# ScalarE writes the fp16 high half from the raw image, GpSimd makes the normalised image for the low half

**Trace summary.** The page is one execution under the profiler, slowest core; times in us unless marked ns, Lnnn a source line. Parts: engine busy times, 40 slices in busy tenths (PEclk is TensorE's granted clock), DMA queues, the critical chain, the costliest instruction groups (busy, mean ns, idle before and its releaser), DMA issues. The chain is left out here.

```text
span 669.5 us, 17825 instructions
## 1 busy us (share of the span) xinstructions
PE 543.5 (81%) x7434; PEld 369.2 (55%) x7434; DVE 518.8 (77%) x1393; ACT 372.9 (56%) x564; POOL 158.3 (24%) x99
## 2 busy tenths in 40 slices
PE   0254657588999899989998899889997998899886
PEld 0143545355576566656765666666665675444543
DVE  5657759867889887988799888889898888867532
ACT  4414626563686567854885388637774524455242
POOL 0600400151205220430235021602061200221120
PEclk9996658788999899998999999999999899999889
DMA  6660190174018700790049204940293004201012
GB/s 261 89 227 1 26 275 18 64 128 188 2 32 185 259 2 3 199 295 13 2 159 242 106 2 142 192 174 2 59 204 119 2 6 154 95 32 64 32 63 95
DMA packets 80240, 70.53 MB, mean 105 GB/s; under 512 B 67616, under 2 KB 67616, under 8 KB 80032
## 3 DMA queue, kind: packets, MB, share of 16 engines
q1 hardware_dynamic: 80160, 69.39, 37.0%
HBM read 35.83 MB, written 16.78 MB: 79 GB/s over the span
## 5 line engine op out<-in xcount | busy, mean ns | idle before, releaser
L410 POOL TENSOR_TENSOR x_l<-x,x_h 128x1024 f16<-128x1024 f32 x32 | 68.9, 2154 | 86.1 <-ACT x_h L537 84.8
L428 POOL TENSOR_TENSOR x_l<-xs,x_h 128x1024 f16<-128x1024 f32 (+1 forms) x32 | 69.0, 2171 | 77.3 <-ACT x_h L524 77.3
L529 ACT ACTIVATE x<-x,gshift,gscale 128x1024 f32<-128x1024 f32 x32 | 39.5, 1234 | 57.4 <-DVE gshift L863 57.4
L999 DVE SCALAR_TENSOR_TENSOR pg_l<-ps,pg_h 128x512 f16<-128x512 f32 x64 | 43.7, 683 | 34.2 <-ACT pg_h L477 34.1
L477 ACT ACTIVATE pg_h<-ps 128x512 f16<-128x512 f32 x64 | 37.7, 595 | 52.6 <-PE ps L1234 52.6
L1228 PE MATMUL ps<-wpg_h,x_h 128*128 128x256 f16 x256 | 63.0, 284 | 0.0
L1228 PE MATMUL ps<-wpg_l,x_h 128*128 128x256 f16 x256 | 62.3, 282 | 0.0
L1228 PE MATMUL ps<-x_h,a_h 128*128 128x512 f16 x128 | 49.1, 384 | 6.0 <-DVE a_h L1022 5.9
L404 POOL TENSOR_TENSOR rstd<-gv,minus_half 128x2 f32<-128x2 f32 x16 | 11.2, 698 | 170.8 <-DVE gv L827 170.8
L1228 PE MATMUL ps<-mp_h,x_h 128*128 128x32 f16 x768 | 42.0, 178 | 10.2 <-ACT x_h L524 8.9
L1228 PE MATMUL ps<-rec_h,w2t_h 128*128 128x512 f16 x128 | 49.1, 384 | 0.9 <-DVE x L991 0.6
(11 more groups left out here) (229 smaller groups left out, 1506.2 us busy)
## 6 DMA issues: line engine op xcount, KB each, us to landing
image<-x_dram SPq DMA_DIRECT2D x16, 1024.0 KB, 7.4
xres<-x_dram SPq DMA_DIRECT2D x16, 1024.0 KB, 6.7
out_dram<-pack SPq DMA_DIRECT2D x16, 512.0 KB, 6.2
out_dram<-ob SPq DMA_DIRECT2D x16, 512.0 KB, 4.3
pack<-pack_dram SPq DMA_DIRECT2D x1, 1280.0 KB, 12.0
pack<-pack_dram SPq DMA_DIRECT2D x1, 939.0 KB, 5.3
xt_h<-x_h SPq DMA_TRANSPOSE x16, 5.1
xt_l<-x_l SPq DMA_TRANSPOSE x16, 5.1
```

Source lines behind the costliest of these rows:

```text
L410: nc.gpsimd.tensor_tensor(x1l[:, i, ct, :], x1[:, i, ct, :], x1h[:, i, ct, :], ALU.subtract).then_inc(pool_gn2.sem, 1)
L428: nc.gpsimd.tensor_tensor(xl[:, k, 0:n], xs[:, k, 0:n], xh[:, k, 0:n], ALU.subtract).then_inc(pool_gn1.sem, 1)
L529: nc.scalar.activation(x1[:, i, ct, :], x1[:, i, ct, :], ACT.Identity, bias=gshift2[:, ct:ct + 1], scale=gscale2[:, ct:ct + 1]).then_inc(a ...
L999: nc.vector.scalar_tensor_tensor(pl[:, 2 * j:2 * j + 2, :].rearrange("p t c -> p (t c)"), ps[:, 4 + j % 2, :], S_PHI / (S_XN * S_W), ph[:, ...
```

**Old kernel.**

- time, median of 3: 668.57 us (668.47 to 670.22)
- the profiled execution, its own time: 671.44 us
- its span: 669.5 us
- TensorE busy: 543.5 us, 81%
- VectorE busy: 518.8 us, 77%
- ScalarE busy: 372.9 us, 56%
- GpSimd busy: 158.3 us, 24%

**Task.**

```python
def _gn(v, G=32, eps=1e-05):
    g = v.reshape(B_, G, C_ // G, H_, W_)
    m = jnp.mean(g, axis=(2, 3, 4), keepdims=True)
    s = jnp.var(g, axis=(2, 3, 4), keepdims=True)
    return ((g - m) / jnp.sqrt(s + eps)).reshape(v.shape)
...
x = x + _L0_conv_ref(_gn(x), ...)   # 1x1 conv, three EM rounds (softmax, means, norm), rebuild, relu, 1x1 conv, batch norm
x = x + _L1_conv_ref(_gn(x), ...)   # theta, phi, g as 1x1 convs, (theta phi / N) g, 1x1 conv, batch norm
```

**Modification.** Both normalisations of ScalarE into fp32 are gone. `x_hi` and `x1_hi` now apply scale and shift to the raw image and write fp16 at once. GpSimd applies the same scale and shift to the raw image into an fp32 tile (`xs` as before, and a new single tile `x1n` for x1), and subtracts the high half from that. Waits follow: the next image is loaded after GpSimd's and ScalarE's last reads, and scale and shift are overwritten after both.

```diff
+        x1n = sb("x1n", [P, N])
...
             def x1_lo(c, i):
                 for ct in range(CT):
+                    if ct:
+                        pool.wait_ge(*pool_gn2(c, "x1l0"))
+                    else:
+                        pool.wait_ge(*vec_gn2(c, "gshift"))
+                        if exists(c - 1):
+                            pool.wait_ge(*pool_gn2(c - 1, "x1l1"))
+                    nc.gpsimd.tensor_scalar(x1n[:, :], x1[:, i, ct, :], gscale2[:, ct:ct + 1], gshift2[:, ct:ct + 1],
+                                            ALU.mult, ALU.add).then_inc(pool_gn2.sem, 1)
+                    pool.wait_ge(*pool_gn2(c, f"x1s{ct}"))
                     pool.wait_ge(*act_gn2(c, f"x1h{ct}"))
-                    nc.gpsimd.tensor_tensor(x1l[:, i, ct, :], x1[:, i, ct, :], x1h[:, i, ct, :],
+                    nc.gpsimd.tensor_tensor(x1l[:, i, ct, :], x1n[:, :], x1h[:, i, ct, :],
                                             ALU.subtract).then_inc(pool_gn2.sem, 1)
...
+                        n = N if em else FIRST
+                        pool.wait_ge(*vec_gn1(g, "gshift"))
+                        if exists(g - 1):
+                            pool.wait_ge(*pool_gn1(g - 1, f"xl{k}"))
+                        nc.gpsimd.tensor_scalar(xs[:, k, 0:n], x[:, k, 0:n], gscale1[:, k:k + 1], gshift1[:, k:k + 1],
+                                                ALU.mult, ALU.add).then_inc(pool_gn1.sem, 1)
+                        pool.wait_ge(*pool_gn1(g, f"xs{k}"))
                         pool.wait_ge(*act_xh(g, f"xh{k}"))
...
-            def norm_x(g, k, n=N):
+            def x_hi(g, k, n=N):
                 act.wait_ge(*vec_gn1(g, "gshift"))
                 if exists(g - 1):
+                    act.wait_ge(*pe_em(g - 1, "logits2"))
                     act.wait_ge(*pool_gn1(g - 1, f"xl{k}"))
-                nc.scalar.activation(xs[:, k, 0:n], x[:, k, 0:n], ACT.Identity, bias=gshift1[:, k:k + 1],
-                                     scale=gscale1[:, k:k + 1]).then_inc(act_gn1.sem, 1)
...
-                nc.scalar.activation(xh[:, k, 0:n], xs[:, k, 0:n], ACT.Copy).then_inc(act_xh.sem, 1)
-
-            def norm_x1(c, i, ct):
+                nc.scalar.activation(xh[:, k, 0:n], x[:, k, 0:n], ACT.Identity, bias=gshift1[:, k:k + 1],
+                                     scale=gscale1[:, k:k + 1]).then_inc(act_xh.sem, 1)
...
-                nc.scalar.activation(x1h[:, i, ct, :], x1[:, i, ct, :], ACT.Copy).then_inc(act_gn2.sem, 1)
+                nc.scalar.activation(x1h[:, i, ct, :], x1[:, i, ct, :], ACT.Identity, bias=gshift2[:, ct:ct + 1],
+                                     scale=gscale2[:, ct:ct + 1]).then_inc(act_gn2.sem, 1)
```

More of the change, by code:

```diff
@@ L225, in build @@
         vec_gn1 = steps("vec_gn1", GN_GROUP + ["gscale", "gshift"])
-        pool_gn1 = steps("pool_gn1", ["rstd", "xl0", "xl1", "xl2", "xl3"])
+        pool_gn1 = steps("pool_gn1", ["rstd"] + [f"{n}{k}" for k in range(PC) for n in ("xs", "xl")])
         act_sum = steps("act_sum", [f"sum{k}" for k in range(PC)])
-        act_gn1 = steps("act_gn1", [f"sumsq{k}" for k in range(PC)] + [f"xs{k}" for k in range(PC)])
+        act_gn1 = steps("act_gn1", [f"sumsq{k}" for k in range(PC)])
         act_xh = steps("act_xh", [f"xh{k}" for k in range(PC)])
@@ L259, in build @@
                         + ["gscale", "mshift", "gshift", "sig", "diag", "mres"])
-        pool_gn2 = steps("pool_gn2", ["rstd", "x1l0", "x1l1"])
-        act_gn2 = steps("act_gn2", ["x1s0", "x1h0", "x1s1", "x1h1"])
+        pool_gn2 = steps("pool_gn2", ["rstd", "x1s0", "x1l0", "x1s1", "x1l1"])
+        act_gn2 = steps("act_gn2", ["x1h0", "x1h1"])
         act_l1 = steps("act_l1", ["ph0", "ph1", "ph2", "ph3"])
@@ L361, in slot @@
                 if more:
-                    sp.wait_ge(*act_gn1(t + 1, "xs3"))
+                    sp.wait_ge(*pool_gn1(t + 1, "xs3"))
+                    sp.wait_ge(*act_xh(t + 1, "xh3"))
                     if not exists(t):
@@ L423, in slot @@
                             root_x1(a)
+                        n = N if em else FIRST
[5 more added lines that the diff above has]
+                        pool.wait_ge(*pool_gn1(g, f"xs{k}"))
                         pool.wait_ge(*act_xh(g, f"xh{k}"))
-                        n = N if em else FIRST
                         nc.gpsimd.tensor_tensor(xl[:, k, 0:n], xs[:, k, 0:n], xh[:, k, 0:n],
@@ L509, in sumsq_x, with x1_hi @@
                                      accum_out=sum1[:, k, 1:2]).then_inc(act_gn1.sem, 1)
-            def norm_x(g, k, n=N):
+            def x_hi(g, k, n=N):
                 act.wait_ge(*vec_gn1(g, "gshift"))
                 if exists(g - 1):
+                    act.wait_ge(*pe_em(g - 1, "logits2"))
                     act.wait_ge(*pool_gn1(g - 1, f"xl{k}"))
-                nc.scalar.activation(xs[:, k, 0:n], x[:, k, 0:n], ACT.Identity, bias=gshift1[:, k:k + 1],
-                                     scale=gscale1[:, k:k + 1]).then_inc(act_gn1.sem, 1)
[L519 to L523, removed]
-                nc.scalar.activation(xh[:, k, 0:n], xs[:, k, 0:n], ACT.Copy).then_inc(act_xh.sem, 1)
-            def norm_x1(c, i, ct):
+                nc.scalar.activation(xh[:, k, 0:n], x[:, k, 0:n], ACT.Identity, bias=gshift1[:, k:k + 1],
+                                     scale=gscale1[:, k:k + 1]).then_inc(act_xh.sem, 1)
+            def x1_hi(c, i, ct):
                 act.wait_ge(*vec_gn2(c, "gshift"))
[L529 to L534, removed]
                 if exists(c - PAIR):
                     act.wait_ge(*pe_out(c - PAIR, "fin3"))
-                nc.scalar.activation(x1h[:, i, ct, :], x1[:, i, ct, :], ACT.Copy).then_inc(act_gn2.sem, 1)
+                nc.scalar.activation(x1h[:, i, ct, :], x1[:, i, ct, :], ACT.Identity, bias=gshift2[:, ct:ct + 1],
+                                     scale=gscale2[:, ct:ct + 1]).then_inc(act_gn2.sem, 1)
             def slot(t, em, cv, lp, lq, gn):
@@ L552, in slot @@
                     x1_hi(p, 1, 0)
-                    norm_x1(p, 1, 1)
                     x1_hi(p, 1, 1)
@@ L606, in slot @@
                     for k in range(PC):
-                        norm_x(g, k, FIRST)
                         x_hi(g, k, FIRST)
-                if gn and not first:
-                    norm_x(g, 0)
                 if lp:
@@ L615, in slot @@
                     finish(a - 2, 0, t - 2, 3, 2)
-                if gn and not first:
-                    norm_x(g, 1)
-                    norm_x(g, 2)
                 if cv:
@@ L635, in slot @@
                     x_hi(g, 1)
-                    norm_x(g, 3)
                     x_hi(g, 2)
@@ L645, in slot @@
                     for ct in range(CT):
-                        norm_x1(a, 0, ct)
                         x1_hi(a, 0, ct)
@@ L675, in slot @@
                     finish(p, 1, t - 2, 3, 2)
-                if cv:
-                    norm_x1(b, 1, 0)
             slots(slot)
@@ L846, in affine_x @@
                 if exists(g - 1):
-                    dve.wait_ge(*act_gn1(g - 1, "xs3"))
+                    dve.wait_ge(*act_xh(g - 1, "xh3"))
+                    dve.wait_ge(*pool_gn1(g - 1, "xs3"))
                 nc.vector.tensor_scalar(gscale1[:, :], rstd1[:, :], S_XN, None, ALU.mult).then_inc(vec_gn1.sem, 1)
@@ L857, in affine_x1 @@
                 if exists(c - 1):
-                    dve.wait_ge(*act_gn2(c - 1, "x1s1"))
+                    dve.wait_ge(*act_gn2(c - 1, "x1h1"))
+                    dve.wait_ge(*pool_gn2(c - 1, "x1s1"))
                 nc.vector.tensor_scalar(gscale2[:, :], rstd2[:, :], S_XN, None, ALU.mult).then_inc(vec_gn2.sem, 1)
```

**Predicted.** The prediction took the kernel as bound by GpSimd where it hands x1's low half to TensorE. It summed 668.6 + 13 (six slots) + 3 (start) to about 684 us, range 672 to 706.

**Outcome.** Run time went up by 2.4%.

The kernel became slower: 687.05 us (median of 4 runs, 682.76 to 688.99) against 668.52 us, a ratio of 1.0245 (95% interval 1.0219 to 1.0271).

What follows compares the result with a forecast made beforehand.

Steps and rivals of the forecast that it cites:

- There the kernel is bound by GpSimd: At the handover of x1's low half, TensorE waits 0.65 us for GpSimd; the delay counts in full, six slots, 13 us.
- The duration of a pass, put at 1.5 us: GpSimd's normalising pass over 128x1024, no row giving its duration: taken as 1.5 us, between floor 1.06 and ceiling 2.15.
- the prediction's own sum: GpSimd's queue from x's first low half at 276.85 to x1's second: 295.8 instead of 293.65, 2.15 us later.
- About 3 us at the start: At the start, four more passes ahead of the four low halves of 640 for the first logits add about 3 us.
- More GpSimd work may hold VectorE too: A small VectorE operation took 1.08 us during GpSimd's subtraction; more such holding was left to the range's upper end.
- The way to the other side: With passes at their floor, ScalarE's shorter queue gives EM chains about 1.2 us per slot: near 663 us; faster 0.10.

**Why the prediction was right, and where its reason failed.**

It said 684 us and the kernel took 687.05; the direction and the size came out, the way there did not.

**The main cause.** GpSimd's added and moved work holds VectorE's operations inside their instructions, and VectorE's queue sets the length of a slot. VectorE, with the same 1,393 instructions, was busy for 544.6 us instead of 518.8. In a slot at full clock its first operation of the next pair's softmax, the maximum over the logits, began 2.43 us later and the slot took 2.42 us more. It is mainly GpSimd's subtractions, moved in time, that hold VectorE: with each pass replaced by a power of five columns, about as long and with hardly any work in memory, a slot at full clock was still 2.00 us longer than before. Two parts of the change do it. The passes over x push the last subtraction of x back, and the shift of x1, two elements per partition, is held to that subtraction's end: 2.13 us instead of 0.16. With the change made for x alone the kernel took 682.10 us, and a slot at full clock was 1.74 us longer. And the earlier high half of x1 brings GpSimd's work ahead of VectorE's `a_l`, the low part of the other image's map: 2.49 us instead of 0.69. With the change made for x1 alone it took 676.67 us, and a slot was 0.59 us longer. The two together, 2.33, make nearly the whole.

**"There the kernel is bound by GpSimd."** This step, that the end of x1's second low half in GpSimd's queue sets the pace, failed. The prediction read it from TensorE's 0.65 us wait for the low half. With GpSimd's 64 passes left out that low half came 0.53 us sooner than in the kernel before, yet the slot was 1.66 us longer and the kernel took 680.26 us. In the same run VectorE's maximum came 1.69 us later. In the kernel after both come 2.43 us later, so that trace alone cannot tell them apart; this run and the one with the passes replaced by small powers (low half 2.19 us later, maximum 2.02, slot 2.00) can. And with the passes left out and one wait that keeps GpSimd off `a_l`, the maximum was within 0.10 us of its place of before, and slots at a mean clock of 0.98 took 71.23 and 71.17 us against 70.82 and 71.46 before. Whether the late low half would hold the slot by itself, with VectorE free, was not tried.

**The duration of a pass, put at 1.5 us.** It was 1.20, with 0.08 to the next instruction. With 1.28 the prediction's own sum gives, from the end of x's first low half at 276.85, 276.85 + 2 x 1.28 + 4.30 = 283.71, so the root at 283.78 as in the kernel before, then 0.70 + 3 x 1.28 + 6.45 more: 294.77, which is 1.12 us late, or 6.7 us in six slots instead of 13. The measured lateness was 2.43. Of the 1.31 us that this sum lacks, 0.76 is a later root, ahead of which GpSimd stood waiting 0.61 us for VectorE's group variance, and 0.31 the second pass over x1, which was held while VectorE made `a_l`. The two errors, a pass too dear and VectorE's waiting left out of the sum, nearly cancelled; that the number came out so close is luck.

**"About 3 us at the start."** Some 1 us came. The four passes of 640 elements took 5.6 us in all (3.75 by the prediction's own 1.5 us for 1024). But GpSimd began 1.53 us after its first power instead of 3.22, and the four subtractions took 1.49 us each instead of 2.30, so the last of these low halves ended 13.35 us after that power instead of 12.29. In the time nothing is seen of it: the second pair's power came 48.73 us after the first instead of 48.79, with the granted clock at 0.98 instead of 0.90.

**"More GpSimd work may hold VectorE too", left to the upper end of the range.** It was the main term. The row that showed it was on the table: 1.08 us for a two-element operation while GpSimd subtracted.

**The way to the other side, 663 us from ScalarE's shorter queue.** (Six slots of the 1.2 us that it counts would make 661.) Nothing came of it. With the passes left out, and one wait that keeps GpSimd off `a_l`, the kernel still took 674.31 us. TensorE's two waits for x1, 1.18 and 0.65 us, had become one of 1.81, and behind it the granted clock fell to 0.50 (1.2 GHz) in three slots of four. In a slot at a mean clock of 0.95 this run took 71.97 us, against 70.13 for the kernel before at 1.00. That the longer single wait made the clock fall is not shown: in the fourth slot the clock stood through it, in one slot of the kernel before it fell to 0.56 behind the two short waits, and no run here changed that wait alone. Some slots of every kernel here ran below full clock, so the whole-run times carry some microseconds that the slot's queues do not explain. The plainest case: with x's four passes moved ahead of its subtractions a slot at full clock took 71.07 us instead of 72.55, and the kernel still took 685.93 us; the cause of that stays open.

**What to carry to other kernels.**

Before work is moved to GpSimd, list VectorE's operations that read two operands from SBUF in the stretches where it will run, and the copies and scalings that a trace of the kernel before shows held, and price each of them at up to the rest of a GpSimd instruction, however small it is. Starting GpSimd sooner is a change of the same kind as giving it more work: it can cross an operation that used to slip in ahead. And where two engines come late by the same amount, make the run that moves one of them alone before naming the bound.

**What the runs showed of the hardware.**

VectorE operations with two operands in SBUF that began while a GpSimd subtraction ran did not end before it did. In the kernel after the shift over 128x2 ended at 439.58 us, GpSimd's subtraction at 439.56; with the passes left out `a_l` took 2.51 us instead of 0.69. Not every operation is held. With one operand in PSUM it did not show: the low part of `rec` took 682 ns on average in the kernel after and 681 before. And a copy over 128x2 with one SBUF operand (`mres`), begun at 439.79 us while GpSimd's pass ran from 439.68 to 440.88, took 0.17 us, against 0.16 before. The Trainium skill, SBUF — State Buffer, section "SBUF: two separate sides", says that the port pair which VectorE and GpSimd share is an exclusive lock: of a GpSimd instruction and a VectorE one that runs in a two-port mode, or has two SBUF inputs while the GpSimd one reads SBUF, whichever starts first has the pair for its whole instruction and the other blocks. These rows agree. It works the other way too: the second pass over x1, begun at 443.27 while `a_l` ran to 443.71, took 1.51 us instead of 1.20.

A normalising pass of GpSimd with two scalars per partition over 128x1024 fp32 took 1.20 us, its two-input subtraction 2.13; a power over 128x5 took 1.17.
